# Attention over a 64 x 64 image: the next head's preparation placed inside the present head's last block, in the maxima's PSUM banks

## Chip, cores and metric

The kernel runs on one core of one Trainium2 chip. The metric is device time in microseconds (us) of one execution. The profiled execution is a further one, recorded by the hardware profiler; its span runs from the first to the last instruction of the core. The TensorE clock that the chip grants has two levels, 1.2 and 2.4 GHz; the profile gives it as a share of the higher (0.50 and 1.00).

## What is computed

Two layers on `x` of shape 2 x 256 x 64 x 64, each `x = x + layer(group_norm(x))`. Layer 0 is attention with relative position logits, layer 1 a Mamba block. Only layer 0 is touched by the change:

```python
qkv = einsum('bchw,oc->bohw', x, qkv_w)            # 4 heads, 64 wide
attn = einsum('bnd,bdm->bnm', q, k) * SCALE + pos_embed_rel(q, height_rel, width_rel)
attn = softmax(attn, axis=-1)                      # 4096 x 4096 per head
out = einsum('bnm,bmd->bnd', attn, v)
```

The position term is the sum of a height part (query column, key row) and a width part (query row, key column); each is a product of `q` with a window of 64 of 127 relative vectors.

## The kernel before

`attention_layer` runs, for each of two images, group norm, the values of all heads (kept in DRAM as `v_rows`), and then four heads in a loop: eight heads in all. Work on five engines is ordered by hand: each engine has a program of its own, and semaphores join them. SP and POOL issue the transfers (SP from its queue, POOL from its own).

**A head's preparation.** The keys and queries of all 4096 positions come from 8 projection units of TensorE (512 positions each, two matmuls in fp32, L563), into the four score banks in turn (`unit_bank`). ScalarE (ACT) copies the scaled key's high part to the lower half of `k_hl` (L361) and the query to `q_all` (L362); VectorE (DVE) forms the key's low part in the upper half of `k_hl` (L431). Then 8 width units follow (8 matmuls of 64 x 64 each, L572), all with their outputs on partitions 64 to 127; ACT copies a unit to the upper half of `w_all` (L365), and after it DVE copies it to the lower half (L435). POOL sends the high keys from `k_hl` on to `k_pos` and `k_row` (L294), in two halves.

**Maxima.** Softmax subtracts a bound per query: the maximum over the keys of the scores with the width part, by key row, plus the height part. For one block of 512 queries that takes 32 matmuls (L591) into the two banks of `mx`, each followed by a DVE reduction (L446); then DVE adds the heights and reduces again (`query_max`, L454, L456), ACT makes the rows to subtract (`less_max`, L380), TensorE turns them (`turn`, L598), ACT and DVE read them back as an operand of the scores (`r_hi` L387, `r_lo` L460).

**Blocks.** A head has 8 blocks of 512 queries (`NB`), a block 16 groups of 256 keys (`NG`). In group g TensorE makes two score tiles: `scores` L606, L607 and, in 8 of 16 groups, L610 for the width part; in the groups of `ADD` DVE adds the width part from `w_all` instead (`add_width`, L466). ACT takes the exponential (L405), POOL sums it (L318, L322), and TensorE weighs the values with it two groups later (`weigh`, L620, two column halves). Four buffers hold exponentials (`RP`). Beside this, block i readies block i + 1: its maxima at groups 0 to 10 (`MAX_AT`), `query_max` at 11, `turn` at 13, `r_lo` at 15. The last two weighings of a block, its totals (L630), their spread (L638) and the normalising (L484, L487) run in the next block.

**Heads.** `main_blocks` calls `body` with `before` and `after`, which say whether there is a block before and after. Block 0 has none before, block 7 none after: it finishes its own weighing and totals, and the next head begins with its preparation. First maxima, height logits (`height_logits`, L581) and the operands of blocks 0 and 1 (`first_operands`, `other_operand`, L336 to L345) are made between heads too. SP loads all values of a head (L252) when the last head's weighing is done.

## Times and profile before

| | us |
|---|---|
| median of 3 runs | 6477.51 (6474.32 to 6482.48) |
| the profiled execution | 6472.15 |
| its span | 6470.4 |
| of it up to the first exponential of head 0 | 151.7 |
| four heads of image 0, from the first to the last exponential | 1951.2 |
| from there to the first exponential of image 1 | 148.9 |
| four heads of image 1 | 1953.7 |
| the second layer | 2264.9 |

A row of the view by windows has a stretch of the span (from : to) and its length, then the busy time, with the count of instructions in brackets, of TensorE (PE), its weight loads (PEld), DVE, ACT and POOL, then the granted clock (PEclk), the transfers' share and GB/s. A view of lines gives groups of like instructions with their mean length and the idle time before them. In a timeline a row begins with its start; several like rows are merged, with their count.

### The profile page before, as it was taken

The numbers are of one execution on the slowest core, as the hardware profiler recorded it, in microseconds if no ns is written. First come the engines' busy times: TensorE is split into PE (matmuls) and PEld (weight loads), VectorE is DVE, ScalarE is ACT, GpSimd is POOL, SyncE is SP. The second block draws the span as 40 slices with busy tenths as digits, with TensorE's granted clock in tenths as the row PEclk, the third lists the DMA queues.
The fourth block names the chain that finished last, engine by engine and source line by source line (L and its number), as shares of the span: only waits on it lengthen the run. The fifth ranks groups of instructions, "written<-read, shape, count | busy, mean of one in ns | idle before, by whom it ended". The sixth has DMA issues, their size and how long they took to land. (4 is left out here: it accounts for less than half of the span.)

```text
span 6470.4 us, 70485 instructions
## 1 busy us (share of the span) xinstructions
PE 5835.4 (90%) x19664; PEld 2846.2 (44%) x19664; DVE 4488.5 (69%) x5065; ACT 2977.9 (46%) x4438; POOL 3980.2 (62%) x1771
## 2 busy tenths in 40 slices
PE   6998999999899699999999989969999999999997
PEld 4454455444554444445444455423333333333332
DVE  3665664665665466566466566538888888898889
ACT  2443444343444244344434344435565556655664
POOL 0764665566467076466556646726667766677666
PEclk8998998899899699899889989979999999999999
DMA  3001001000000200100100000022222222222222
GB/s 90 4 5 26 4 5 26 2 5 15 15 5 5 75 4 5 26 4 5 26 2 5 15 15 5 5 99 71 70 75 76 81 73 70 77 82 75 73 73 72
DMA packets 145710, 237.82 MB, mean 37 GB/s; under 512 B 53392, under 2 KB 54160, under 8 KB 140960
## 3 DMA queue, kind: packets, MB, share of 16 engines
q1 hardware_dynamic: 142416, 214.41, 10.9%
q0 software_dynamic: 2960, 19.47, 1.5%
q8 instruction: 147, 2.41, 0.2%
q14 instruction: 187, 1.53, 0.1%
HBM read 191.35 MB, written 25.69 MB: 34 GB/s over the span
## 5 line engine op out<-in xcount | busy, mean ns | idle before, releaser
L322 POOL TENSOR_TENSOR a_p_sum<-a_p_sum,a_probs 128x1024 f32<-128x1024 f32 x896 | 2135.6, 2383 | 830.6 <-ACT a_probs L405 789.7
L405 ACT ACTIVATE a_probs<-a_scores 128x1024 f32<-128x1024 f32 x1024 | 1042.0, 1024 | 1971.2 <-DVE a_scores L466 1060.4
L446 DVE TENSOR_REDUCE a_col_max<-a_mx 128x8 f32<-128x512 f32 x2048 | 1347.8, 686 | 599.1 <-PE a_mx L591 596.0
L953 POOL TENSOR_TENSOR m_work<-m_du,m_work 128x1024 f32<-128x1024 f32 x512 | 1217.3, 2389 | 549.6 <-DVE m_work L1102 433.9
L1127 DVE TENSOR_TENSOR_SCAN m_work<-m_da,m_state,m_work 128x512 f32<-128x512 f32 x1024 | 1255.5, 1267 | 98.9 <-ACT m_da L1053 90.2
L620 PE MATMUL a_oa<-a_probs,a_v 128*64 128x512 f32 x4096 | 1112.8, 622 | 9.9 <-ACT a_probs L405 6.1
L1223 PE MATMUL m_yp<-m_work,m_ident 128*128 128x512 f32 x2048 | 1051.1, 637 | 0.0
L606 PE MATMUL a_scores<-a_m_lo,a_k_hl 128*128 128x512 f32 x2048 | 922.2, 450 | 116.9 <-ACT a_probs L405 109.7
L591 PE MATMUL a_mx<-a_k_pos,a_m_hi 128*128 128x512 f32 x2048 | 899.7, 474 | 64.6 <-DVE a_col_max L446 51.9
L466 DVE TENSOR_TENSOR a_scores<-a_scores,a_w 128x1024 f32<-128x1024 f32 x512 | 622.6, 1226 | 390.0 <-PE a_scores L607 389.5
L607 PE MATMUL a_scores<-a_m_pos,a_k_row 128*128 128x512 f32 x2048 | 813.5, 397 | 0.0
L1053 ACT ACTIVATE m_da<-m_delta,m_a_neg 128x512 f32<-128x512 f32 x1024 | 681.0, 683 | 240.6 <-DVE m_work L1127 237.0
L606 PEld LDWEIGHTS a_scores<-a_m_lo,a_k_hl 128*128 128x128 f32 x2048 | 388.7, 190 | 827.9 <-ACT a_probs L405 518.4
L1102 DVE TENSOR_TENSOR m_work<-m_work,m_cb 128x1024 f32<-128x1024 f32 x512 | 616.8, 1205 | 112.0 <-DVE m_work L1127 60.5
L591 PEld LDWEIGHTS a_mx<-a_k_pos,a_m_hi 128*128 128x128 f32 x2048 | 412.4, 202 | 415.7 <-DVE a_col_max L446 359.8
L1223 PEld LDWEIGHTS m_yp<-m_work,m_ident 128*128 128x128 f32 x2048 | 355.9, 193 | 382.0 <-issue 381.7
L1216 PE MATMUL m_cb<-m_bc,m_pick 64*128 64x512 f32 x512 | 257.9, 504 | 189.1 <-DVE m_work L1102 173.6
L607 PEld LDWEIGHTS a_scores<-a_m_pos,a_k_row 128*128 128x128 f32 x2048 | 391.1, 191 | 47.1
L610 PE MATMUL a_scores<-a_m_w,a_x_twice 128*128 128x512 f32 x1024 | 406.4, 397 | 0.0
L318 POOL TENSOR_TENSOR a_p_sum<-a_probs 128x1024 f32<-128x1024 f32 x64 | 152.4, 2382 | 405.9 <-ACT a_probs L405 405.9
L1216 PEld LDWEIGHTS m_cb<-m_bc,m_pick 64*128 64x128 f32 x512 | 95.3, 186 | 602.9 <-DVE m_work L1102 347.3
L620 PEld LDWEIGHTS a_oa<-a_probs,a_v 128*64 128x64 f32 x4096 | 203.9, 135 | 323.2 <-issue 270.9
(141 smaller groups left out, 5212.9 us busy)
## 6 DMA issues: line engine op xcount, KB each, us to landing
m_work<-b_rows SPq DMA_DIRECT2D x512, 256.0 KB, 3.2
a_xn<-x SPq DMA_DIRECT2D x2, 4096.0 KB, 16.4
v_rows<-a_probs SPq DMA_DIRECT2D x128, 64.0 KB, 1.8
a_v<-v_rows SPq DMA_DIRECT2D x8, 1024.0 KB, 7.0
a_x_res<-x SPq DMA_DIRECT2D x64, 128.0 KB, 2.7
a_k_pos<-a_k_hl POOLq DMA_DIRECT2D x16, 512.0 KB, 4.3
a_k_row<-a_k_hl POOLq DMA_DIRECT2D x16, 512.0 KB, 7.0
x<-a_x_res SPq DMA_DIRECT2D x64, 128.0 KB, 2.3
```

What stands on the lines that cost most here:

```text
L322: nc.gpsimd.tensor_tensor(p_sum[:, sl, :, :], p_sum[:, sl, :, :], probs[:, g % RP, :, :], ALU.add).then_inc(sum_pool, 1)
L405: nc.scalar.activation(probs[:, g % RP, :, :], sc[:, g % 2, :, :], ACT.Exp).then_inc(exp_act, 1)
L446: nc.vector.tensor_reduce(col_max[:, qt, c * 8:(c + 1) * 8], mx[:, k % 2, :].rearrange("p (y x) -> p y x", x=WW), AX.X, ALU.max).then_inc( ...
L466: nc.vector.tensor_tensor(sc[:, g % 2, :, :], sc[:, g % 2, :, :], w_all[:, bass.ds(i * QB, QB)].unsqueeze(1).to_broadcast([P, GK, QB]), AL ...
L591: nc.tensor.matmul(mx[:, k % 2, :], m_hi[:, sl, qt * P:(qt + 1) * P], k_pos[:, c * 512:(c + 1) * 512], start=True, stop=True).then_inc(mx_ ...
L606: nc.tensor.matmul(sc[:, g % 2, j, :], k_hl[:, keys], m_lo[:, sl, :], start=True, stop=False)
L607: mm = nc.tensor.matmul(sc[:, g % 2, j, :], k_row[:, keys], m_pos[:, sl, kt // (NKT // 2), :], start=False, stop=(g in ADD))
L620: mm = nc.tensor.matmul(oa[j * D:(j + 1) * D, :], v_all[:, g * GK + j, :], probs[:, g % RP, j, :], start=(g == 0), stop=(g == NG - 1))
L953: nc.gpsimd.tensor_tensor(h[:, st % HR, :, :], du[:, q, 2 * pair:2 * pair + 2, :], b_all[:, st % BR, :].unsqueeze(1).to_broadcast([P, 2, T ...
L1053: nc.scalar.activation(da[:, da_bank(i, q), :], delta[:, q, 2 * pair + j, :], ACT.Exp, scale=a_neg[:, 2 * pair + j, n:n + 1]).then_inc(da_ ...
L1127: nc.vector.tensor_tensor_scan(h[:, st % HR, j, :], da[:, da_bank(i, q), :], h[:, st % HR, j, :], state[:, k, n:n + 1], ALU.mult, ALU.add) ...
L1223: mm = nc.tensor.matmul(yp[:, j, :], ident[:, :], hc[:, slot, j, :], start=(n == 0), stop=(n == NS - 1))
```

## The change

The keys' high part now goes straight into `k_pos`, where the maxima read it, and the low part into the upper half of a doubled query tile (`q_both`); three POOL transfers then bring both to `k_hl` and `k_row`. Preparation units use the two banks of `mx` (`prep_bank`) and no longer the score banks, and there are 4 width units of 16 matmuls in place of 8 of 8: neighbouring matmuls write partitions 0 to 63 and 64 to 127. ACT reads the lower and DVE the upper half of such a bank, and each writes it to both halves of `w_all`.

The loop over heads is cut into first, middle and last (`all_heads`). In a last block that has a next head (`after == 3`), the next head H + 1 is readied between the groups: projection units two to a group at g 0 to 3, width units one to a group at g 4 to 7, first operands at 7, heights at 8, maxima at 8 to 12 (6, 6, 7, 7, 6), low parts on POOL at 10 and 11, `query_max` and `less_max` at 13, `turn` and `r_hi` at 14, `r_lo` and the second heights at 15. In that block, and in the last block of a last head, TensorE adds the width part in all 16 groups. The next head's block 0 then runs as any block with one before it. Keys' first half goes over at g 10 of the last block, the second at g 1 of the next head's first; values likewise by halves.

```diff
-PREP_UNITS = 16
+PREP_UNITS = 12
-        q_all = sb("a_q", [D, L])
+        q_both = sb("a_q", [P, L])
+        q_all, k_low = q_both[0:D, :], q_both[D:P, :].bitcast(F32R)
+        UNIT_AT = {0: (0, 1), 1: (2, 3), 2: (4, 5), 3: (6, 7), 4: (8,), 5: (9,), 6: (10,), 7: (11,)}
+        LEAD_FIRST, LEAD_HEIGHT, LEAD_OTHER, LEAD_LOW, LEAD_SECOND = 7, 8, 8, (10, 11), 10
+        LEAD_COUNT = {8: 6, 9: 6, 10: 7, 11: 7, 12: 6}
+        LEAD_QUERY, LEAD_LESS, LEAD_TURN, LEAD_R_HI, LEAD_R_LO, LEAD_NEXT, LEAD_KEYS = 13, 13, 14, 14, 15, 15, 10
+        def prep_bank(u):
+            return mx[:, u % 2, :]
-            body(NB // 2 - 1, 1, 2, 0)
+            body(NB // 2 - 1, 1, 2, 0 if last else 3)
+        def all_heads(e, head):
+            head(0, True, False)
+            with e.Fori(1, HEADS - 1) as h:
+                head(h, False, False)
+            head(HEADS - 1, False, True)
...
+                        values_in(h + 1, 0, H * NB * NG + (NB - 1) * NG + NG // 2)
...
+                    def keys_over(H, part, scored):
+                        pool.wait_ge(prep_act, H * PREP_ACT + 8 * part + 8)
+                        pool.wait_ge(prep_dve, H * PREP_DVE + 4 * part + 4)
+                        pool.wait_ge(score_mm, scored)
+                        for dst, src in ((k_hl[0:D], k_pos[0:D]), (k_row[0:D], k_pos[0:D]), (k_hl[D:P], k_low)):
+                            pool.dma_start(dst[:, keys], src[:, keys]).then_inc(k_in[part], 16)
...
+                        if u < 8:
+                            nc.scalar.activation(k_pos[0:D, cols], prep_bank(u)[0:D, :], ACT.Copy, scale=SCALE).then_inc(prep_act, 1)
+                            nc.scalar.activation(q_all[:, cols], prep_bank(u)[D:P, :], ACT.Copy).then_inc(prep_act, 1)
+                        else:
+                            for side in range(2):
+                                nc.scalar.activation(width_rows(0, u, side), prep_bank(u)[0:D, :].rearrange("p (x y) -> p x y", x=8),
...
+                            width = not (near and g in ADD)
...
+                            if after == 3:
+                                for u in UNIT_AT.get(g, ()):
+                                    unit(H + 1, u)
+                                if g == LEAD_HEIGHT:
+                                    height_logits(B + 1, 0, B)
+                                if g == LEAD_TURN:
+                                    turn(B + 1)
+                                if g == LEAD_NEXT:
+                                    pe.wait_ge(rh_dve, B + 2)
+                                    height_logits(B + 2, 1, B)
```

How instructions stand now is shown at three places; a bracket names the semaphores that the row waits for. First TensorE in group 1 of a last block, before (L606 to L610 scores, L620 weighing):

```order
L606 MATMUL a_scores<-a_m_lo,a_k_hl 128x512 [waits a_exp_act]
L607 MATMUL a_scores<-a_m_pos,a_k_row 128x512
L610 MATMUL a_scores<-a_m_w,a_x_twice 128x512
L606 MATMUL a_scores<-a_m_lo,a_k_hl 128x512
L607 MATMUL a_scores<-a_m_pos,a_k_row 128x512
L610 MATMUL a_scores<-a_m_w,a_x_twice 128x512
L616 REGISTER_ALU
L620 MATMUL a_oa<-a_probs,a_v 64x512 [waits a_exp_act]
```

and now, from the weighing of that group on (L667 a projection unit):

```order
L722 MATMUL a_oa<-a_probs,a_v 64x512 [waits a_exp_act]
L722 MATMUL a_oa<-a_probs,a_v 64x512
L657 ISA
L658 ISA [waits a_prep_act]
L667 MATMUL a_mx<-a_xn,a_w_head 128x512 [waits a_prep_dve]
L667 MATMUL a_mx<-a_xn,a_w_head 128x512
L657 REGISTER_ALU
L658 REGISTER_ALU [waits a_prep_act]
```

Two units stand behind the weighing, each waiting for the readers of the bank two units back. Second, TensorE from width unit 11 in group 7 to the first maxima in group 8 (L673 the unit, L693 a maximum):

```order
L673 MATMUL a_mx<-a_q,a_wrel 64x64 [waits a_prep_dve]
L673 MATMUL a_mx<-a_q,a_wrel 64x64 x15
L707 REGISTER_ALU
L708 MATMUL a_scores<-a_m_lo,a_k_hl 128x512 [waits a_exp_act]
L709 MATMUL a_scores<-a_m_pos,a_k_row 128x512
L712 MATMUL a_scores<-a_m_w,a_x_twice 128x512
L689 ISA
L693 MATMUL a_mx<-a_k_pos,a_m_hi 128x512 [waits a_lo_dve,a_first_act]
L708 MATMUL a_scores<-a_m_lo,a_k_hl 128x512
```

One score tile stands between the last width unit and the first maximum, which waits for operands that ACT makes from that unit. Third, TensorE where the next head's block 0 begins:

```order
L683 MATMUL a_mi<-a_hrel,a_q_blk 128x65 [waits a_out_dve,a_first_act]
L683 MATMUL a_mi<-a_hrel,a_q_blk 128x65 x3
L238 UNCONDITIONAL_BRANCH
L238 ISA
L722 MATMUL a_oa<-a_probs,a_v 64x512 [waits a_exp_act]
L722 MATMUL a_oa<-a_probs,a_v 64x512
L766 REGISTER_ALU
L767 ISA [waits a_lo_dve]
L768 ISA [waits a_blk_act]
L770 ISA [waits a_low_pool]
L707 ISA [waits a_k_in0]
L708 MATMUL a_scores<-a_m_lo,a_k_hl 128x512 [waits a_exp_act]
```

Where the weighing's end, totals and a new head's preparation stood, the scores of the next head follow after one late weighing and four waits.

## Rows read from the trace of the kernel before

**Rows 1.** The page, part 2: busy tenths of TensorE and its clock, 40 slices.

```profile
PE   6998999999899699999999989969999999999997
PEclk8998998899899699899889989979999999999999
```

**Rows 2.** Windows: last block's first score to next head's block 1, six of them; sum.

```profile
531.09:708.94 177.85, 155.94 (x601) 86.59 (x601) 88.80 (x117) 68.17 (x92) 79.33 (x40) 0.81 0.10 22
1041.48:1221.08 179.60, 157.16 (x601) 87.33 (x601) 88.82 (x117) 68.16 (x92) 78.42 (x39) 0.80 0.09 22
...
sum 1071.14, PE 938.78 PEld 521.30 DVE 532.92 ACT 409.02 POOL 474.47; mean PE 156.46 PEld 86.88 DVE 88.82 ACT 68.17 POOL 79.08
```

**Rows 3.** Windows, the first of these stretches in parts, and one middle block.

```profile
531.09:574.90 43.81, 42.57 (x176) 20.14 (x176) 13.46 (x14) 17.31 (x17) 38.28 (x17) 1.00 0.03 7
574.90:585.40 10.50, 5.54 (x24) 5.05 (x24) 2.93 (x5) 1.28 (x1) 2.59 (x2) 0.58 0.02 5
585.40:602.50 17.10, 16.36 (x32) 6.94 (x32) 4.78 (x7) 8.87 (x15) 1.06 (x2) 0.86 0.55 141
602.50:619.90 17.40, 14.33 (x128) 14.17 (x128) 8.84 (x9) 8.74 (x9) 1.02 (x2) 0.64 0.34 68
619.90:648.50 28.60, 24.12 (x40) 10.92 (x40) 21.15 (x33) 5.74 (x10) 2.52 (x2) 0.50 0.00 1
648.50:657.30 8.80, 3.87 (x16) 3.36 (x17) 2.92 (x5) 3.56 (x9) 0.00 (x0) 0.50 0.00 0
657.30:708.94 51.64, 49.16 (x185) 26.01 (x185) 34.73 (x44) 22.67 (x31) 33.86 (x16) 0.95 0.00 1
763.79:819.21 55.42, 51.95 (x218) 27.46 (x217) 38.27 (x51) 23.68 (x32) 38.34 (x18) 1.00 0.02 6
```

**Rows 4.** Windows: a last block's group, width on TensorE or DVE; around a middle block's turn.

```profile
538.96:541.56 2.60, 2.60 (x12) 1.25 (x10) 0.00 (x0) 1.93 (x2) 1.26 (x1) 1.00 0.02 6
563.58:565.72 2.14, 2.14 (x11) 0.87 (x9) 1.25 (x2) 1.03 (x1) 2.06 (x2) 1.00 0.00 0
...
1034.10:1037.50 3.40, 3.40 (x14) 2.18 (x11) 1.01 (x1) 3.04 (x6) 2.26 (x2) 0.51 0.00 0
```

**Rows 5.** Timeline, weight loads of two successive passes of a projection unit.

```profile
591.40 0.19 PEld L563 LDWEIGHTS a_scores<-a_xn,a_w_head 128*128 128x128 f32 x1 [0.24 <-issue]
...
591.83 0.19 PEld L563 LDWEIGHTS a_scores<-a_xn,a_w_head 128*128 128x128 f32 x1 [0.24 <-issue]
```

**Rows 6.** Timeline, TensorE in a last block: a weighing, then the totals.

```profile
540.55 1.08 PE L620 MATMUL a_oa<-a_probs,a_v 128*64 128x512 f32 x4
...
544.16 1.95 PE L630 MATMUL a_mi<-a_ones,a_p_sum 128*128 128x1 f32 x16
```

**Rows 7.** Lines between heads, 574.9 to 657.3: count, busy us, mean ns, idle before.

```profile
L572 PE MATMUL a_scores<-a_q,a_wrel 64*64 64x64 f32 x128 | 14.3, 284 | 1.6 <-DVE a_k_hl L431 1.6
...
L365 ACT ACTIVATE a_w<-a_scores 64x512 f32<-64x512 f32 x8 | 8.2, 1019 | 7.6 <-PE a_scores L572 7.6
L435 DVE COPY a_w<-a_scores 64x512 f32<-64x512 f32 x8 | 8.2, 1019 | 8.5 <-ACT a_w L365 8.5
...
L338 ACT ACTIVATE a_m_hi<-a_w 64x512 fp32r<-64x512 f32 x2 | 1.3, 626 | 0.0
```

**Rows 8.** Timeline, DVE in a middle block: two maxima reduced back to back.

```profile
880.52 1.29 DVE L446 TENSOR_REDUCE a_col_max<-a_mx 128x8 f32<-128x512 f32 x2 [0.23 <-PE a_mx L591]
```

**Rows 9.** Timeline, end of a middle block: heights added, maxima subtracted, turned.

```profile
1026.48 3.21 DVE L454 TENSOR_TENSOR a_row_sum<-a_rh,a_col_max 64x256 f32<-64x256 f32 x2
...
1032.36 2.57 ACT L380 ACTIVATE a_r_less<-a_rh,a_q_max 64x128 f32<-64x128 f32 x8
...
1035.22 1.97 PE L598 MATMUL a_mx<-a_ident,a_r_less 128*128 128x128 f32 x8
```

**Rows 10.** The page, part 6: transfers; KB each, median us from issue to landing.

```profile
a_v<-v_rows SPq DMA_DIRECT2D x8, 1024.0 KB, 7.0
...
a_k_row<-a_k_hl POOLq DMA_DIRECT2D x16, 512.0 KB, 7.0
```

More of the change, by code:

```diff
@@ L209, in unit_bank, with width_rows, main_blocks @@
             return sc[:, (u % 4) // 2, u % 2, :]
-        def main_blocks(e, body):
-            body(0, 0, 0, 2)
-            body(0, 1, 1, 2)
+        def prep_bank(u):
+            return mx[:, u % 2, :]
+        def width_rows(half, u, side):
+            x0 = 16 * (u - 8) + 8 * half
+            return w_all[side * D:side * D + D, :].rearrange("p (y x) -> p x y", x=WW)[:, x0:x0 + 8, :]
+        def main_blocks(e, body, first, last):
+            body(0, 0, 0 if first else 2, 2)
+            body(0, 1, 2, 2)
             with e.Fori(1, NB // 2 - 1) as ii:
@@ L303, in low_parts @@
                         pool.wait_ge(low_pool, 2 * B + 1 + n)
-                    low_parts(H * NB, 0, 0, 0, H * NB * NG)
-                    low_parts(H * NB, 0, 0, 1, H * NB * NG)
+                    if first:
+                        for part in range(2):
+                            keys_over(H, part, H * NB * NG)
+                        low_parts(H * NB, 0, 0, 0, H * NB * NG)
+                        low_parts(H * NB, 0, 0, 1, H * NB * NG)
                     def body(ii, sl, before, after):
@@ L323, in body @@
                                                         ALU.add).then_inc(sum_pool, 1)
-                    main_blocks(pool, body)
+                    main_blocks(pool, body, first, last)
+                all_heads(pool, head)
         @block.scalar
@@ new lines, in units_done @@
+                    def units_done(H):
+                        act.wait_ge(prep_act, H * PREP_ACT + PREP_ACT)
+                        act.wait_ge(prep_dve, H * PREP_DVE + PREP_DVE)
+                        stand_apart(act, passed)
+                    if first:
+                        for u in range(PREP_UNITS):
+                            take_unit(H, u)
+                        units_done(H)
+                        first_operands(H, 0, 0)
+                        for n in range(BLK_ACT):
+                            other_operand(0, 0, n)
@@ L398, in body @@
                         for g in range(NG):
-                            if g in ADD:
-                                act.wait_ge(add_dve, added(B, g))
+                            if after in (1, 2) and g in ADD:
+                                act.wait_ge(add_dve, added(H, i, g))
                             else:
@@ L413, in body @@
                                 first_operands(H, i + 2, sl)
-                    main_blocks(act, body)
+                            if after == 3:
+                                for u in UNIT_AT.get(g, ()):
+                                    take_unit(H + 1, u)
+                                if g == LEAD_FIRST:
+                                    units_done(H + 1)
+                                    first_operands(H + 1, 0, 0)
+                                if g == LEAD_OTHER:
+                                    for n in range(BLK_ACT):
+                                        other_operand(0, 0, n)
+                                if g == LEAD_SECOND:
+                                    first_operands(H + 1, 1, 1)
+                    main_blocks(act, body, first, last)
+                all_heads(act, head)
         @block.vector
@@ L518, in body @@
                             invert_totals(B + 1)
-                            normalise(B + 1, i, sl)
-                    main_blocks(dve, body)
+                            normalise(B + 1, sl)
+                    main_blocks(dve, body, first, last)
+                all_heads(dve, head)
         @block.tensor
@@ L599, in turn, with scores @@
                         mm.then_inc(tr_mm, 1)
-                    def scores(B, g, j, sl):
+                    def scores(B, g, j, sl, width):
                         kt = g * GK + j
@@ L653, in body, with late @@
                         B = H * NB + i
+                        opens = isinstance(i, int) and i == 0
+                        near = after in (1, 2)
+                        def late(g):
+                            weigh(B - 1, NG - 2 + g)
+                        if opens and before:
+                            late(0)
                         pe.wait_ge(lo_dve, B + 1)
@@ L691, in body @@
                             spread(B + 1)
-                    main_blocks(pe, body)
+                    main_blocks(pe, body, first, last)
+                all_heads(pe, head)
 def mamba_layer(nc, x1, out, b_rows, w_to, b_to, w_in, conv_w, conv_b, w_x, w_dt, b_dt, a_log, d_skip, w_out, w_from, b_from,
```

264 lines of the change are left out of this document (148 added, 116 removed).

## Prediction

> **What bounds the kernel now.** The page first: TensorE is at 90% or more in most slices, and its slices fall to 6, 8 or 9 at the same places at which the granted clock falls to 8 or 9 [rows 1]. So time is to be looked for at those places: the changes of head. Then windows over them [rows 2]: from the first score of a head's last block to the first score of the next head's block 1 pass 177.85 to 179.60 us; the six changes of head within an image take 1071.1 us together, 178.5 each (two of the six rows stand there, and their sum). The clock over such a stretch is 0.80 or 0.81. Then the parts of one stretch [rows 3]: 43.8 us of a last block, then 82.4 us (574.90 to 657.30) in which no score of any block is made, then block 0 in 51.6. In those 82.4 us TensorE is busy 64 us, but DVE 41, ACT 28 and POOL 7, one row added to the next: there the three wait for each other in a chain, from 619.90 on at the lower clock. A middle block takes 55.4 us with TensorE at 51.9 and DVE at 38.3: in a block TensorE's order is the bound, and POOL, DVE and ACT have room.
>
> **What the change does to a change of head.** The 82.4 us go; what was done in them comes into the last block, between scores. I add that block up group by group on TensorE, since everything new stands in its order.
>
> Groups 0 to 3: a group with the width part on TensorE takes 2.60 us [rows 4], four take 10.4. A projection unit is four passes 0.43 apart [rows 5], 1.71; eight are 13.7. Its readers, two ACT copies and one DVE instruction, have the time of the other unit and a group's scores. At group 2 the weighing waits for DVE to take the previous block's result, behind the key parts: about 1.0 by my reckoning of DVE's order. Together **25.1**.
>
> Groups 4 to 7: 10.4 again, the totals 1.95 [rows 6], their spread about 1.0 (eight such passes where the totals have sixteen). Then four width units. 128 passes of the old units took 14.3 us [rows 7], 0.11 each, so a unit of 16 matmuls, 32 passes, takes 3.52 if they go as before. But neighbours now write different halves of the partitions, and no row shows such small matmuls so. The nearest row is the weighing, which is laid out in the same two halves: its four passes of 512 columns take 1.01 us to the next instruction on TensorE [rows 4, 6], where four of the projections' passes take 1.71. So halves do run side by side there. I take full overlap, 1.76 a unit, 7.0 together, and keep 3.52 as the other end; nothing lies outside, as more than two at a time has no place. Together **20.4**. A unit's readers need 2.04 on ACT and as much on DVE (two copies of 1.02 [rows 7]) beside an exponential: they fit into a group of 4.4.
>
> The hand-over in group 8: the first maximum waits for three operands (0.63 each [rows 7]) that ACT makes after its copies from unit 11: 2.04 + 1.9 + 0.2 for wakings, less 0.7 for the one score tile that stands between. **3.4** of idle TensorE.
>
> Groups 8 to 12: 32 maxima with two banks. Two reductions back to back take 1.29 [rows 8]; after its last maximum of a group TensorE does the weighing and the next score tile, and DVE is idle for about 1.4 of that. Six maxima a group come to 5.35 (four waited for at 0.65 each, 1.0 weighing, two score tiles of 0.7, 0.3 for the first ones), seven to 6.0; the five groups 28.0, and the heights 1.0. **29.0**. DVE's own work in them, 32 x 0.65 = 20.8, is the lower end.
>
> Groups 13 to 15 up to the next head's first score: 3 x 2.60; the turn, 1.0 at the higher clock (1.97 at the lower [rows 4, 9]); a wait for it of 1.4, since the heights are added in 3.2 where POOL is busy and the subtraction takes 2.57 [rows 9]; second heights 1.0; the late weighing 1.0. **12.2**. Reading the turned rows back, 1.0 on ACT and 1.2 on DVE, lies under the last group, the heights and the late weighing.
>
> That makes **90.1** for the last block. Block 0 becomes a block like the others, 55.4 [rows 3], with the late weighing counted already: **54.4**. To this 3.0 for the clock: TensorE is idle before group 8's maxima and before the turn, and around a middle block's turn the lower level was granted for 3.4 us [rows 4]; twice that at half pace is 3. And 1.0 for a branch between heads that now lies in the stream. Together **148.5** against 178.5: **30.0 less** a change of head, 180 for six.
>
> **Edits off that path.** An image's first head is still prepared ahead of its scores. There the width units now take the longer of 1.76 and of their readers, 2.04 and a waking, with two banks: 4 x 2.2 = 8.8 for 14.3, less 1.2 for projections that run against two banks in place of four: **4.3 less**, twice. If passes do not overlap it is 0. In the last block of a last head eight groups go from 2.14 to 2.60 [rows 4], 3.7 more; the end waits less for POOL, which is behind now by a wait that I put at 1.2: **2.5 more**, twice. POOL issues six key transfers a head where it issued four, about 0.5 us each; behind them stand its sums, and behind those, four groups later, the exponentials: POOL has 38 us of work in a last block [rows 3] that becomes 90 long, and at the next head's group 1 it is 1.6 late in a block in which it idles 17. The keys' first half leaves five groups before block 0, its second half seven before it is read, 20 us or more, where 512 KB land in 7.0 [rows 10]; a half of the values is 512 KB as well, with eight groups of time on SP. These cost nothing, and would cost their 7 us if they were issued late; in SP's order they stand behind stores that end at group 6.
>
> **The sum.** 180 + 8.6 - 5.0 = 183.6 less. The profiled execution took 6472.15 us; the median of the runs is 5.4 above it. 6472.2 - 183.6 + 5.4 = 6294.0.
>
> **Rivals.**
>
> *Width units that do not overlap.* For it: 64 columns are short beside 512, and no row tells what sets their 0.11, the array or the issuing. Against it: the weighing's halves. Price: 1.76 more for each of 24 units and no gain at the images' starts, 42.2 + 8.6, **6344.8**. The Trainium skill's page "TensorE: Matmul & The Clock Gate", in the part on packing small matmuls, says that a weight load overlaps matmuls in flight only when its row group differs; both halves here read partitions 0 to 63, so by it the units would go at the old pace, and the time would be this rival's. The weighing's rows speak against it, for long passes. Chance 0.25.
>
> *The chain of the first bound is not hidden.* Heights, subtraction, turn and reading back took 8.8 us with nothing beside them, from 648.50 to 657.30 [rows 3], of which I count 2.4. If the four waits at the next head's first score end last, up to 6.4 a change of head come back: 38, **6332**. For it: in [rows 9] DVE's part was 3.2 where POOL was busy. Against it: three groups stand between the last maximum and that score. Chance 0.10.
>
> *A fuller overlap.* DVE without idle time over the maxima, no loss of clock: 7.2 + 3 a change of head, 61 in all, **6233**. Chance 0.06, since TensorE's order forbids most of it.
>
> *The lower clock for the whole last block: slower.* Width units alone did not hold the higher level: in 602.50 to 619.90 the clock fell to 0.50, and the 28.6 us of maxima behind it ran at 0.50 throughout [rows 3]. Both now stand in one block of which they are a third of TensorE's work. If they pull the level down and it stays down from group 0 to 15, a pass of 512 columns takes twice as long: 1.9 more for each of 16 groups, 1.7 for each of 8 projection units, 0.14 for each maximum, 4 for totals, turn and heights, in all 53 us more, which makes it 201 against 178.5: 23 slower for each of six; 6477.5 + 138 - 3.6 is **6612**. It decides where more than 30 of those 53 come, that is where over half of the block runs at 0.50. Against it: scores and weighings stand in every group, and blocks with these hold 1.00 [rows 3]. Chance 0.03.
>
> That nothing overlaps, because a wait in TensorE's order holds the scores back, is covered by the second and fourth: every wait is for readers that are at most two units behind.
>
> **How the numbers follow.** Forecast 0.56, width units at the old pace 0.25, chain not hidden 0.10, fuller overlap 0.06, slower 0.03. The likeliest gives 6294. The range takes in the second and third cases with some loss of clock beside them (30 us) and, below, two thirds of the fuller overlap (40 us): 6255 to 6375. A measurement of this kernel can tell 0.2%, 13 us, from no change. All cases but the last are far beyond that: faster 0.96, same 0.01, slower 0.03.
>
> **What would show it.** In the new profile: no stretch of 80 us without scores between heads inside an image; from a last block's first score to block 1's, 148 us (156 by the first rival, 155 by the second); width units of 1.8 us (3.5); in group 8 an idle time of TensorE of 3.4 that ends with ACT; in groups 9 to 12 maxima ended by DVE's reductions; the clock of the stretch above 0.95. A stretch of 175 or more, or a clock below 0.8 in the last block, would make the forecast wrong.

## The result and the profile after

The changed kernel takes 6314.4 us (median of 4 runs, 6306.3 to 6320.9), the kernel before beside it 6480.0 (6474.3 to 6490.0): a ratio of 0.9741, with 0.9727 to 0.9756 as its 95% interval. The forecast was 6294, the range 6255 to 6375. The profiled execution took 6312.2 (span 6310.1, clock 0.957), 160 less than the profiled execution of before.

The slices of the page first, in answer to [rows 1]:

```profile
PE   6999999999997899999999999789999999999997
PEclk8999999999999799999999999889999999999999
```

The dips at the six changes of head inside an image are gone, from TensorE and from its clock. Those that are left, in the first, in the 13th and 14th and in the 26th and 27th slice, are the starts of the two images and the way into the second layer, which are no changes of head. Then the windows over the changes of head, from a last block's first score to the next head's block 1, in answer to [rows 2] (columns as there):

```profile
526.16:677.87 151.71, 140.37 (x619) 76.53 (x617) 79.31 (x109) 67.28 (x91) 80.29 (x41) 0.93 0.14 33
1008.85:1159.12 150.27, 138.78 (x618) 74.85 (x616) 79.25 (x109) 67.30 (x91) 81.26 (x42) 0.95 0.15 34
...
2543.47:2689.69 146.22, 134.52 (x618) 72.75 (x616) 79.29 (x109) 67.32 (x91) 79.43 (x41) 0.99 0.15 34
...
sum 905.17, PE 835.49 PEld 451.47 DVE 475.75 ACT 403.63 POOL 482.83; mean PE 139.25 PEld 75.24 DVE 79.29 ACT 67.27 POOL 80.47
```

The six take 905.2 where they took 1071.1, 150.9 each for 178.5. TensorE is busy 139 of the 151. The length follows the last column but two: 146.2 at a clock of 0.99, 150.3 at 0.95, 151.7 at 0.93.

Where the 160 us of the two profiled executions come from: changes of head 166.0 less, the first image's start 5.5 less, its first block 0.5 less, the way from image 0 to image 1 0.2 less (188.3 to 188.0, from the first score of head 3's last block to the first score of head 4). Against it stand 3.0 more in the last block of the last head, 3.4 more in the middle blocks and 5.5 more behind the last score. These 5.5 have two parts: attention ends 5.1 sooner behind its last score (DVE's last addition 9.2 behind it, where it was 14.3), and the second layer, code that the change does not touch, takes 10.6 more. Its windows, before and after:

```profile
4216.68:6470.40 2253.72, 2022.05 (x4296) 777.36 (x4296) 1912.55 (x1687) 1287.73 (x2154) 1509.30 (x641) 0.96 0.24 77
```

```profile
4045.82:6310.10 2264.28, 2036.05 (x4296) 782.11 (x4296) 1912.35 (x1687) 1287.59 (x2154) 1504.72 (x641) 0.95 0.25 76
```

The parts of the fourth of these changes, which has the least of the lower clock: groups 0 to 3, 4 to 7, 8, 9 to 12, 13 to 15 with the late weighing, and block 0 (in answer to [rows 3]):

```profile
2543.47:2568.89 25.42, 23.87 (x74) 11.02 (x73) 6.76 (x10) 13.22 (x19) 11.43 (x5) 1.00 0.00 1
2568.89:2590.01 21.12, 21.12 (x195) 14.81 (x193) 8.83 (x11) 11.81 (x13) 8.14 (x4) 1.00 0.03 7
2590.01:2601.39 11.38, 7.38 (x27) 4.03 (x25) 6.03 (x8) 7.19 (x10) 3.72 (x2) 0.85 0.01 2
2601.39:2625.07 23.68, 20.69 (x67) 9.83 (x67) 17.54 (x28) 5.76 (x7) 13.62 (x9) 1.00 0.38 89
2625.07:2635.91 10.84, 10.72 (x52) 5.72 (x50) 2.81 (x5) 6.65 (x12) 6.54 (x3) 1.00 0.01 2
2635.91:2689.69 53.78, 50.73 (x214) 27.34 (x212) 37.32 (x49) 22.68 (x31) 35.98 (x20) 1.00 0.22 50
```

TensorE is idle in three places: 1.55 in group 2, 4.0 in group 8, 3.0 over groups 9 to 12. The timeline of TensorE names what ends the idle time in group 2 (first row), and in group 8 (last row), behind width unit 11 and the next score tile:

```profile
2558.72 1.08 PE L722 MATMUL a_oa<-a_probs,a_v 128*64 128x512 f32 x4 [1.55 <-DVE a_weighed L562]
...
2588.09 1.98 PE L673 MATMUL a_mx<-a_q,a_wrel 64*64 64x64 f32 x32
2590.01 0.50 PE L708 MATMUL a_scores<-a_m_lo,a_k_hl 128*128 128x512 f32 x1
...
2594.34 0.79 PE L693 MATMUL a_mx<-a_k_pos,a_m_hi 128*128 128x512 f32 x1 [3.36 <-ACT a_m_hi L389]
```

A width unit of 32 passes takes 1.92 to the next instruction (2588.09 to 2590.01), 0.06 a pass where 128 passes of before took 0.11 each [rows 7]. The first maximum waits 3.36 for ACT's operands.

The lower clock, in three stretches of 3.4 us: in group 5 of the second change, in group 8 of the second and of the fourth:

```profile
1041.10:1044.50 3.40, 3.40 (x8) 1.84 (x10) 2.04 (x2) 2.78 (x3) 0.00 (x0) 0.50 0.00 0
1061.60:1065.00 3.40, 3.04 (x8) 1.74 (x6) 1.98 (x3) 1.92 (x3) 0.79 (x1) 0.50 0.00 0
2594.20:2597.60 3.40, 2.93 (x6) 1.82 (x6) 1.41 (x3) 1.21 (x3) 0.00 (x0) 0.50 0.00 0
```

The second and third begin where the idle time of group 8 ends. The first stands behind the totals and a width unit, and TensorE has no idle time from the start of group 4 on.

The end of the chain, in answer to [rows 9]: heights added, maxima subtracted, turned.

```profile
2624.97 0.87 DVE L541 TENSOR_TENSOR a_row_sum<-a_rh,a_col_max 64x256 f32<-64x256 f32 x2
...
2627.81 2.58 ACT L445 ACTIVATE a_r_less<-a_rh,a_q_max 64x128 f32<-64x128 f32 x8
2627.94 2.39 POOL L371 TENSOR_TENSOR a_p_sum<-a_p_sum,a_probs 128x1024 f32<-128x1024 f32 x1 [3.02 <-ACT a_probs L471]
...
2630.44 1.09 PE L700 MATMUL a_mx<-a_ident,a_r_less 128*128 128x128 f32 x8
```

The additions take 0.87 where they took 3.21, since POOL is idle beside them (the 3.02 in its row), and the turn has next to no idle time ahead of it (0.1). Last the transfers of the page, in answer to [rows 10]:

```profile
a_v<-v_rows SPq DMA_DIRECT2D x16, 512.0 KB, 4.8
a_k_hl<-a_k_pos POOLq DMA_DIRECT2D x16, 512.0 KB, 4.7
a_k_row<-a_k_pos POOLq DMA_DIRECT2D x16, 512.0 KB, 7.1
a_k_hl<-a_q POOLq DMA_DIRECT2D x16, 512.0 KB, 9.2
```

They land in 4.7 to 9.2 us, and no score of a next head waits for one.

### The profile page after: what moved, and what is told of

Read it like the earlier page. It is cut to its first block and busy times, and to the rows that moved or that the text cites. A ratio compares the mean times of both kernels' runs of the same rounds, so it can differ in the third digit from the quotient of the medians.

```text
span 6310.1 us, 70489 instructions
## 1 busy us (share of the span) xinstructions
PE 5748.7 (91%) x19792; PEld 2778.5 (44%) x19792; DVE 4411.5 (70%) x5001; ACT 2973.3 (47%) x4432; POOL 3985.0 (63%) x1787
## 5 line engine op out<-in xcount | busy, mean ns | idle before, releaser
L693 PE MATMUL a_mx<-a_k_pos,a_m_hi 128*128 128x512 f32 x2048 | 859.2, 448 | 90.2 <-DVE a_col_max L533 56.9
L553 DVE TENSOR_TENSOR a_scores<-a_scores,a_w 128x1024 f32<-128x1024 f32 x448 | 544.1, 1226 | 266.9 <-PE a_scores L709 266.6
L693 PEld LDWEIGHTS a_mx<-a_k_pos,a_m_hi 128*128 128x128 f32 x2048 | 399.0, 195 | 410.9 <-DVE a_col_max L533 328.7
L712 PE MATMUL a_scores<-a_m_w,a_x_twice 128*128 128x512 f32 x1152 | 458.3, 398 | 0.0
```

The lines of the kernel that those rows point to most:

```text
L693: nc.tensor.matmul(mx[:, k % 2, :], m_hi[:, sl, qt * P:(qt + 1) * P], k_pos[:, c * 512:(c + 1) * 512], start=True, stop=True).then_inc(mx_ ...
```

## The experiments

Ten kernels ran, each beside the kernel before on the same chip. "Last block" is the mean, over the six changes of head, from a last block's first score to the next head's first score, from the profile. The runs of one kernel spread by 14 to 42 us from the lowest to the highest, so differences of some us are read from the trace.

| run | median, us | ratio to before (95%) | last block, us |
|---|---|---|---|
| the kernel before | 6472.6 to 6480.0 | 1 | 126.9, with the preparation |
| the changed kernel | 6314.4 | 0.9741 (0.9727 to 0.9756) | 96.5 |
| e_units_serial | 6363.0 | 0.9836 (0.9813 to 0.9859) | 104.4 |
| e_between | 6428.4 | 0.9938 (0.9913 to 0.9962) | 120.3, with the preparation |
| e_handover | 6268.8 | 0.9683 (0.9662 to 0.9704) | 89.3 |
| e_spread | 6262.0 | 0.9683 (0.9648 to 0.9718) | 88.6 |
| e_weave | 6237.1 | 0.9630 (0.9614 to 0.9646) | 85.7 |
| e_take_last | 6268.9 | 0.9686 (0.9671 to 0.9701) | 87.4 |
| e_all | 6222.9 | 0.9621 (0.9604 to 0.9639) | 84.0 |
| e_mid | 6212.1 | 0.9592 (0.9578 to 0.9605) | 84.1 |
| e_late | 6267.3 | 0.9678 (0.9655 to 0.9701) | 89.8 |
| e_best | 6195.6 | 0.9552 (0.9531 to 0.9573) | 81.9 |

**Does the alternation make the width units short?** (e_units_serial)

```diff
-                            for j in range(8):
-                                for half in range(2):
+                            for half in range(2):
+                                for j in range(8):
```

> A width unit's 16 matmuls go half by half: first the eight that write partitions 0 to 63, then the eight of 64 to 127, so neighbours no longer write different halves. Nothing else differs from the changed kernel (6314.4 us). If the alternation is what makes a unit take 1.7 us, a unit takes 3.5 (32 passes of 0.11), its readers (2.04 and a waking) stay shorter than that, and the time rises by 1.8 for each of 24 units in last blocks, 43, and by up to 8.6 at the two starts of images: 6355 to 6366. If the passes take 0.053 each in any order (the old 0.11 came from the waiting for banks), units stay at 1.7 and the time within 10 us of 6314.

It took 6363.0, inside the bounds of the first theory. TensorE's timeline, a width unit and the next score:

```profile
3105.97 3.32 PE L673 MATMUL a_mx<-a_q,a_wrel 64*64 64x64 f32 x32
3109.23 0.50 PE L708 MATMUL a_scores<-a_m_lo,a_k_hl 128*128 128x512 f32 x1
```

3.26 to the next instruction for 1.92: the order of the halves is what makes a unit 1.34 shorter. Its direct price is 1.34 x 24 = 32 us. The last blocks grew by 48 (626.6 for 578.8 in sum): the rest is more of the lower clock (0.87 to 0.90 for 0.87 to 0.98) and a longer group 8 (13.7 for 12.1 on the mean).

**Layout or placing?** (e_between)

```diff
-            head(0, True, False)
-            with e.Fori(1, HEADS - 1) as h:
-                head(h, False, False)
-            head(HEADS - 1, False, True)
+            with e.Fori(0, HEADS) as h:
+                head(h, True, True)
```

> The new layout of units, keys and values without the placing: every head is a first and a last one, so it is prepared between heads as before the change, in the two maxima banks, and its own last block has nothing beside it. If the gain comes from the placing, little of it stays: each of eight heads starts 5.5 us sooner (measured at the first image's start) and ends 3.0 later (all 16 groups with the width part on TensorE, measured at the last heads), 20 us less than the kernel before, 6460, with 6445 to 6480 as bounds; the clock between heads is at 0.5 again. If it comes from the layout, the time is within 30 us of 6314.

It took 6428.4, 44 less than the 6472.6 of before beside it where 13 to 20 were expected, and below the bounds of 6445 to 6480: most of the gain is the placing's, but the layout alone brings twice what I gave it. From a last block's last score to the next head's first score pass 77.6 for 86.9. Width units take 8.4 for 14.3, near the 8.8 of the prediction; another 4.2 lie ahead of the first projection (10.8 after the last score for 15.1), and projections in two banks take 0.7 more. The timelines of that piece, first of the kernel before (totals, their spread, first projection):

```profile
577.62 3.57 PE L630 MATMUL a_mi<-a_ones,a_p_sum 128*128 128x1 f32 x16 [2.74 <-POOL a_p_sum L322]
...
581.48 1.97 PE L638 MATMUL a_mi<-a_ident,a_rec 128*64 128x128 f32 x8 [0.28 <-DVE a_rec L479]
...
585.50 1.19 PE L563 MATMUL a_scores<-a_xn,a_w_head 128*128 128x512 f32 x1 [2.06 <-issue]
```

and of this kernel:

```profile
574.49 1.95 PE L731 MATMUL a_mi<-a_ones,a_p_sum 128*128 128x1 f32 x16 [0.90 <-POOL a_p_sum L369]
...
576.71 1.12 PE L739 MATMUL a_mi<-a_ident,a_rec 128*64 128x128 f32 x8 [0.28 <-DVE a_rec L564]
...
581.05 1.19 PE L665 MATMUL a_mx<-a_xn,a_w_head 128*128 128x512 f32 x1 [3.22 <-issue]
```

A last block with all its width parts on TensorE is 2.7 longer to its last score on the mean, but POOL is less behind at its end (0.90 of waiting for 2.74), and the totals and their spread run at the higher clock (1.95 and 1.12 for 3.57 and 1.97). So this edit, costed at 2.5 more, costs nothing: from the last block's first score to the first projection pass 53.6 where 55.1 passed.

**What is the hand-over worth?** (e_handover)

```diff
-        UNIT_AT = {..., 4: (8,), 5: (9,), 6: (10,), 7: (11,)}
-        LEAD_FIRST, ... = 7, ...
+        UNIT_AT = {..., 4: (8, 9), 5: (10,), 6: (11,)}
+        LEAD_FIRST, ... = 6, ...
```

> Width units one group earlier: 8 and 9 in group 4, 10 in 5, 11 in 6; group 7 has none, and the first operands are made in group 6. The maxima stay in groups 8 to 12. By my theory the idle time before the first maximum (3.4 us) goes, and with it the half clock that follows (3.4 us at 0.5, which costs 1.7): 4 to 5 less a change of head, less 1 for the second unit in group 4 waiting for readers, 6289 to 6296 in all. The rival says that reductions are the bound of groups 8 to 12 anyway: DVE's 32 x 0.65 only start sooner and TensorE waits for them instead, so that g 8 shrinks but g 9 to 12 do not; then too the 3.4 are saved, but the low clock stays, 6300. If ACT's copies hold the units in groups 4 to 6 instead (two units 4.1 and an exponential 1.0 in a group), the time is 6310 or more.

It took 6268.8, some 38 less by the ratios where 18 to 25 were expected. Windows over its six last blocks, up to the next head's first score:

```profile
528.06:616.67 88.61, 82.41 (x404) 44.69 (x404) 41.87 (x60) 44.61 (x60) 43.33 (x22) 1.00 0.12 26
...
sum 536.03, PE 498.11 PEld 270.38 DVE 251.55 ACT 267.61 POOL 263.84; mean PE 83.02 PEld 45.06 DVE 41.92 ACT 44.60 POOL 43.97
```

and over those of the changed kernel:

```profile
526.16:623.20 97.04, 88.31 (x406) 48.43 (x404) 42.00 (x60) 44.59 (x60) 43.42 (x22) 0.91 0.10 24
...
sum 578.75, PE 525.98 PEld 284.38 DVE 251.67 ACT 267.54 POOL 264.75; mean PE 87.66 PEld 47.40 DVE 41.94 ACT 44.59 POOL 44.13
```

7.1 less a block. TensorE's busy time falls by 4.6 of it with the same matmuls: that is the clock, which now stands at 0.96 to 1.00. Its idle time falls by 2.5: the 3.4 of group 8 are gone, 0.9 are back in other waits. From group 8 on one stretch at the lower clock is left in the six blocks where there were ten, one of them of 20.5 us and one of 13.7; in groups 4 and 5 there are three for five, which makes 0.6 of the 7.1. So an idle time of 3.4 cost nearly twice its length. The third theory falls: in group 4, which now has two units and takes 8.46, TensorE has no idle time, so ACT's copies do not hold it.

**Do fewer maxima to a group help?** (e_spread)

```diff
-        UNIT_AT = {..., 4: (8,), 5: (9,), 6: (10,), 7: (11,)}
-        LEAD_COUNT = {8: 6, 9: 6, 10: 7, 11: 7, 12: 6}
+        UNIT_AT = {..., 4: (8, 9), 5: (10, 11)}
+        LEAD_COUNT = {7: 5, 8: 6, 9: 6, 10: 5, 11: 5, 12: 5}
```

> Width units two to a group in groups 4 and 5, first operands in group 5, maxima over six groups, 7 to 12 (5, 6, 6, 5, 5, 5) in place of five. If DVE's reductions bind where six or seven stand in a group (5.35 to 6.2 us a group) and less where five do (2.6 of TensorE's own, three waits of 0.65 and 0.3, 4.7), groups 7 to 12 take 30 for the 41 of groups 7 to 12 now, and groups 4 and 5 take 2 x 1.7 more, 0.5 less in 6: 8 us less a change of head, 6266, with 6255 to 6285 as bounds. The rival (TensorE waits for reductions one by one wherever they stand, 0.65 each) gives no more than the kernel whose units are one group earlier.

6262.0 is inside the bounds, but not by my theory: the last block is 88.6, only 0.8 under the kernel before it, which keeps five groups of maxima. A group of five takes 4.93, of six 5.62, of seven 6.2: each maximum adds 0.6 to 0.7, about a reduction, and leaving one out of a group saves that much and adds it elsewhere. The rival was right. TensorE's timeline shows also that the hand-over is back in part, at the first maximum in group 7:

```profile
2565.58 0.50 PE L693 MATMUL a_mx<-a_k_pos,a_m_hi 128*128 128x512 f32 x1 [1.16 <-ACT a_m_hi L389]
```

**Is it DVE's work or TensorE's order that sets these groups?** (e_weave, on e_handover)

```diff
                         nc.tensor.matmul(sc..., k_hl[:, keys], m_lo...)
+                        if between and j == 1:
+                            between()
                         mm = nc.tensor.matmul(sc..., k_row[:, keys], m_pos...)
+                        if between and j == 0:
+                            between()
...
-                            some_max(len(ks))
+                            some_max(1 if weave else len(ks))
                             if g >= 2:
                                 weigh(B, g - 2)
+                                some_max(len(ks))
```

> On the kernel whose width units are one group earlier (6268.8 beside 6472.6 before; groups 8 to 12 of a last block took 31.4 us), only TensorE's order in groups 8 to 12 differs: a first maximum after two matmuls of the first score tile, one after the first matmul of the second tile, one after that tile, the weighing, and then the rest, in place of one between the tiles and all others ahead of the weighing. If a group of six costs 5.62 because DVE has nothing to reduce while TensorE does its weighing and next score tile (1.4 of idle time a group), DVE's own 32 x 0.65 = 20.8 and the heights set these groups: 24 to 26 for 31.4, 5.5 to 7 less a change of head, 33 to 42 in all (6227 to 6236 beside that 6472.6). If the wait from a matmul over its reduction back to TensorE is what costs, in any order, groups of six stay at 5.6 and the time within 8 us.

It took 6237.1: 34 less by the ratios, and 21.8 less in the six last blocks (514.3 for 536.0 in sum), 3.6 each where 5.5 to 7 were expected. The time alone would speak for the first theory in full, but a third of the 34 lies outside the last blocks. DVE's timeline in group 9 of the changed kernel, and then of this one:

```profile
2601.49 0.43 DVE L527 COPY a_rh<-a_mi 128x260 f32<-128x260 f32 x1 [1.35 <-PE a_mi L683]
2602.63 0.69 DVE L533 TENSOR_REDUCE a_col_max<-a_mx 128x8 f32<-128x512 f32 x1 [0.71 <-PE a_mx L693]
2603.56 3.26 DVE L533 TENSOR_REDUCE a_col_max<-a_mx 128x8 f32<-128x512 f32 x5 [0.23 <-PE a_mx L693]
```

```profile
2564.66 0.43 DVE L527 COPY a_rh<-a_mi 128x260 f32<-128x260 f32 x1 [0.34 <-PE a_mi L683]
2565.55 2.06 DVE L533 TENSOR_REDUCE a_col_max<-a_mx 128x8 f32<-128x512 f32 x3 [0.46 <-PE a_mx L693]
2568.35 1.29 DVE L533 TENSOR_REDUCE a_col_max<-a_mx 128x8 f32<-128x512 f32 x2 [0.75 <-PE a_mx L693]
```

With all maxima ahead of the weighing, DVE has nothing to reduce during the weighing, the heights and the next tile (1.35 + 0.71 beside a copy of 0.43); woven, that is 0.34 + 0.46, and 0.75 are lost behind the group's own weighing. A group of six falls from 5.62 to 4.90. So the order was the larger part, and two banks do not carry DVE over a weighing of 1.0.

**Two smaller waits** (e_take_last, on e_handover): the block before is taken at group 1, and DVE adds width parts in the last heads' last blocks again.

```diff
-                            if before and g == TAKE_AT:
+                            if before and g == (1 if after == 3 else TAKE_AT):
...
-                            width = not (near and g in ADD)
+                            width = after == 3 or g not in ADD
```

> On the kernel whose width units are one group earlier, two edits that the trace tells apart. DVE takes the weighed result of the block before at group 1 of a last block, ahead of the key parts of units 2 and 3: group 2 falls from 7.64 to 6.05, 1.6 a change of head, 9.5 in all; if the wait lies elsewhere (in ACT's copies), it stays at 7.64. And in a last head's last block DVE adds the width part in eight groups again: from first to last score 39.5 for 42.45. Two theories for what that is worth: 3.0 each, twice, if the end follows the last score at the same distance; nothing, or up to 1 lost each, if POOL's sums then are further behind, as in the kernel prepared between heads, where a block with the width part on TensorE was 3.0 longer and the first projection came 4.1 sooner after its last score. In all 6253 to 6261 beside 6472.6 before.

Its median, 6268.9, tells nothing apart from 6268.8. In the trace group 2 takes 6.03 for 7.64, so the wait was where the theory put it, and the six last blocks are 11.9 shorter in sum. The last heads' last blocks take 41.1 and 39.5 to their last score for 44.2 and 42.5, but from the first score of such a block to the next image's pass 186.4 where 186.2 passed. To DVE's last addition for the image it is 54.5 and 53.8 where 53.4 and 51.7 passed. So the second theory holds, with 1 and 2 us lost where it had up to 1. The four traces in which DVE adds the width part there (before, e_take_last, e_all, e_mid) have 53.8 to 54.5 for this stretch, the eight in which TensorE does it 51.7 to 53.4.

**Together** (e_all, on e_handover):

> The three edits together (woven maxima, result taken at group 1, width part by DVE in last heads' last blocks) on the kernel whose width units are one group earlier. They lie in different groups, so they add: a last block of 89.3 less 6.2 less 1.6 is 81.5, and the time 6268.8 - 37 - 9.5 - 3 = 6219, 0.961 of before (6210 to 6232). If the clock falls again because TensorE now reaches the turn sooner and waits for it, 2 to 3 a change of head come back, 6235.

6222.9, inside the bounds, and a last block of 84.0 where 81.5 was expected: the 2.5 that e_weave had brought less than expected. No wait of more than 0.12 came at the turn.

**The woven order in every block** (e_mid: the condition is `after` in place of `after == 3`):

> As the run before it, and the woven order in all blocks that ready another one, 56 of them, three maxima in a group. A middle block takes 55.4 with TensorE at 51.9, and two of its three maxima stand one behind the other ahead of the weighing. If their banks' wait makes the 3.5 of idle time, a middle block falls by up to 2 (to 53.4), 112 in all, 6107; if that idle time comes from the addition of the width part on DVE, which stands between the first reduction and the other two, the order on TensorE changes nothing or costs some (the second maximum then holds the second score tile, and so the addition): 6219 or more, up to 60 above.

6212.1. The eight heads' blocks 1 to 6 take 2632.7 in the trace for 2656.1, 0.5 a block where the first theory had 2. TensorE's idle time in them did not fall (3.33 a block for 2.95). So in middle blocks it does not come from the order of the maxima; what sets it was not tried.

**How much room has the chain?** (e_late, on e_handover)

```diff
-        LEAD_COUNT = {8: 6, 9: 6, 10: 7, 11: 7, 12: 6}
-        LEAD_QUERY, LEAD_LESS, LEAD_TURN, LEAD_R_HI, ... = 13, 13, 14, 14, ...
+        LEAD_COUNT = {9: 6, 10: 6, 11: 7, 12: 7, 13: 6}
+        LEAD_QUERY, LEAD_LESS, LEAD_TURN, LEAD_R_HI, ... = 14, 14, 15, 15, ...
```

> How much room the chain to the next head's first score has (second rival of the prediction, priced there at up to 6.4 a change of head). On the kernel whose width units are one group earlier, the 32 maxima stand one group later, in groups 9 to 13; heights are added and maxima subtracted at 14, turn and reading back at 15, so two groups are left where three were. From the last reduction the chain needs 3.2 + 2.6 + 1.0 + 1.0 + 1.2 = 9.0; two groups, the second heights and the late weighing cover 7.2. By my theory 1 to 2.5 of it now show, as a wait ahead of the turn in group 15 and ahead of the next head's first score: a last block of 90.5 to 92 for 89.3, 7 to 15 more in all. By the rival, that the four waits at the first score take what the chain has, up to 6.4 show, 95.7 a block, 38 more in all. No change (89.3) would say that POOL leaves DVE more room here than in a middle block.

A last block of 89.8, 0.5 more. The chain in the timeline (heights added, subtraction, POOL's next sum, turn):

```profile
2605.54 0.87 DVE L541 TENSOR_TENSOR a_row_sum<-a_rh,a_col_max 64x256 f32<-64x256 f32 x2
...
2608.39 2.58 ACT L445 ACTIVATE a_r_less<-a_rh,a_q_max 64x128 f32<-64x128 f32 x8
2608.53 2.38 POOL L371 TENSOR_TENSOR a_p_sum<-a_p_sum,a_probs 128x1024 f32<-128x1024 f32 x1 [3.04 <-ACT a_probs L471]
...
2611.03 1.09 PE L700 MATMUL a_mx<-a_ident,a_r_less 128*128 128x128 f32 x8
```

Group 15 grows from 4.61 to between 6.76 and 8.90; the turn of 1.0 has moved into it from group 14, which falls from 3.63 to 2.60, so that 1.1 to 1.2 of waiting shows in four of the six, and 2.9 and 3.3 in two. These two are the second and the fifth change, at which the loop over the middle heads goes back. There TensorE stands still for 2.12 ahead of the late weighing, in a time for which the profile shows no wait, and the clock falls behind it:

```profile
1089.58 1.56 PE L722 MATMUL a_oa<-a_probs,a_v 128*64 128x512 f32 x4 [2.12 <-issue]
```

Group 8 without maxima and the five groups with them take 1.0 less where the clock stays up, which pays for much of it. The additions take 0.87 again. So with three groups behind the last maximum the chain is hidden, and one group less costs little: the second rival's 6.4 are not in it.

**The best version** (e_best, on the changed kernel: woven maxima in all blocks, the result taken at group 1, and this table, with the maxima of group 7 behind its weighing):

```diff
+        UNIT_AT = {..., 4: (8, 9), 5: (10, 11)}
+        LEAD_COUNT = {7: 4, 8: 6, 9: 6, 10: 6, 11: 5, 12: 5}
```

> Woven maxima in all blocks, result taken at group 1, width units two to a group at 4 and 5, maxima over six groups, 7 to 12 (4, 6, 6, 6, 5, 5), those of group 7 behind its weighing, so that two groups of TensorE's work cover ACT's operands. Against the woven kernel with maxima in five groups (last block 83.4 to 84.5): group 5 takes 7.2 for 5.8, group 6 2.6 for 4.5, group 7 5.0 for 2.6, groups 8 to 12 25.0 for 27.9: 1.7 less, a last block of 82, 10 in all, 6202 beside 6473 before (0.958). If the first maximum waits for operands all the same, group 7 takes 6.5 and nothing is won.

6195.6, 4.5% under the kernel before and by the ratios 1.9% under the changed one. Windows over its last blocks:

```profile
2474.26:2555.90 81.64, 78.67 (x406) 44.51 (x404) 42.68 (x60) 44.35 (x60) 44.43 (x23) 0.98 0.12 28
...
sum 491.26, PE 472.88 PEld 267.13 DVE 256.36 ACT 266.21 POOL 265.02; mean PE 78.81 PEld 44.52 DVE 42.73 ACT 44.37 POOL 44.17
```

The block takes 81.9 where 82 was expected. Group 7 takes 4.8, so the first maximum does not wait for ACT's operands. TensorE is busy 78.8 of 81.9 us: the block is as long as its own work, within 3 us.

## Why the prediction held, and which of its terms were off

The mechanism was the one forecast: the 82 us without scores are gone, the last block carries the preparation, and the steps show where they were said to, but for the wait at the turn, most of the branch, and the cost at the last heads' ends. The time came out 20 above the forecast, by these terms (us a change of head; the fourth change is the one with the least of the lower clock):

| step | forecast | fourth change | mean of six |
|---|---|---|---|
| groups 0 to 3 | 25.1 | 25.4 | 25.4 |
| groups 4 to 7 | 20.4 | 21.1 | 22.3 |
| group 8 | 9.7 | 11.4 | 12.1 |
| groups 9 to 12 | 22.7 | 23.7 | 25.8 |
| groups 13 to 15, late weighing | 12.2 | 10.8 | 10.9 |
| block 0 | 54.4 | 53.8 | 54.4 |
| clock, branch | 4.0 | in the rows above | in the rows above |
| sum | 148.5 | 146.2 | 150.9 |

That a change of head misses by no more than 2.4 is in part luck: the clock (3.4 more than forecast), the maxima (1.0) and the width units (0.6) stand against 2.4 that were put in for the turn and the branch and hardly came.

- *The lower clock* is the term that was mis-sized: 3.0 forecast. One less the granted clock, times the length, gives 8.7, 4.8, 4.8, 1.8, 4.8 and 13.3 over the six last blocks, 6.4 on the mean. I had reckoned twice 3.4 us at half pace, one of them at the turn; there was none at the turn. They came behind group 8's idle time (3.4 us in four blocks, 13.7 and 20.5 in two), again in group 10 or 11 of four blocks, and in group 4 or 5 of five, where TensorE was not idle at all. So one sign failed too: the clock from the last block's first score to block 1 was to be above 0.95, and was 0.93 and 0.91 in two of the six.
- *The hand-over* was right: 3.36 for 3.4, ended by ACT's operands. That it draws the clock down behind it belongs to the term above; e_handover shows both together to be worth 6.5 of its 7.1.
- *Width units*: full overlap was right, 1.92 to the next instruction for 1.76, 0.6 more a block. The first rival falls, and e_units_serial shows that the short units come from the alternating halves. The Trainium skill's page "TensorE: Matmul & The Clock Gate", in its part on packing, would have had the units at the old pace, since both halves read the same rows; the trace does not agree, 0.06 a pass for 0.11. The same part lists a speed-up of 2.38 for three column tiles at once; the trace agrees that columns can be packed so, with 3.26 / 1.92 = 1.7 for two halves.
- *Maxima*: groups 9 to 12 took 1.0 more than forecast at the full clock: 5.62 a group of six and 6.2 a group of seven for 5.35 and 6.0. The cause read from the rows (DVE idle for 1.4 a group over the weighing and the next tile) is borne out by e_weave, which took away 0.7 of the 1.4.
- *The wait for the turn* (1.4) did not come: I took the additions at 3.2 where POOL is busy [rows 9], and POOL was idle beside them. With it the second rival falls; e_late shows the room. *The branch* (1.0) lies in the way of two changes of the six, the second and the fifth, where the loop over the middle heads goes back. There group 15 with the late weighing takes 4.76 and 4.98; in the others it takes 4.61 or 4.62, which is 2.60, the heights' 1.0 and the weighing's 1.0.
- *The wait in group 2* was 1.55 for 1.0, behind the key parts as said.
- *The images' starts and the last heads*: 4.3 less twice and 2.5 more twice were forecast, 3.6 less in sum; the profile has 8.3 less (5.5, 0.5 and 0.2 less, 3.0 more, and 5.1 less from the last score to the end of attention). The price of 2.5 had the wrong sign: a last head's last block is 3.0 longer, but from its first score to DVE's last addition for the image pass 52.6 and 51.7 where 53.8 passed both times. Between the images little of this and of the shorter width units is left (0.2 less), because other pieces are longer in this execution, the projections 16.9 for 14.0.
- *Outside the sum*: the span of the profiled execution fell 23 us short of the forecast of 183.6 less. The six changes of head make 14.0 of it, and 14.0 lie in middle blocks (3.4) and in the second layer (10.6), code that did not change; the starts and ends above give 4.7 back.
- *The slower rival* does not show: the granted clock over a last block was 0.87 at the lowest. *The fuller overlap* (6233) was reached, but only by TensorE's order and the hand-over being changed too.

## What to carry to other kernels

Work that a chain of engines does alone is worth placing into a block whose engines have room, and its gain can be summed group by group from rows of the old trace; what this sum missed was the pace of the clock, most of all behind the one idle time that stayed, so a hand-over deserves a group of other work between producer and reader. Where two engines pass tiles through two banks, look first at what stands between the last of one group and the first of the next: moving matmuls past one weighing gained 3.6 us a block here, thinning out the groups 0.8. Small matmuls of which neighbours write to different halves of the partitions ran side by side here even with the same rows as input: 1.92 us a unit for 3.26.

## What the runs showed of the hardware

- The same two additions on DVE take 0.87 us with POOL idle and 3.21 beside POOL's sums [rows 9]; POOL's row of that time stands below. In the whole trace of the kernel before, each of the 16 additions with no work of POOL's beside it takes 0.42, and the 112 others take 0.66 to 2.50.

```profile
1024.51 4.89 POOL L322 TENSOR_TENSOR a_p_sum<-a_p_sum,a_probs 128x1024 f32<-128x1024 f32 x2
```

- In all six last blocks of the changed kernel TensorE's idle time of 3.4 us was followed by 3.4 us or more at the clock's lower level. Without that idle time the level did not fall in groups 8 and 9 of any block (e_handover).
- The level also fell for 3.4 us where TensorE had not been idle, behind the totals and a width unit. The width unit is not needed for it: the kernel before has the same in group 5 of four blocks, with the totals alone and no idle time of TensorE from group 3 on up to it. The level did so in some blocks and not in others of one execution, with the same instructions; what decides it was not tried.
- The stretch from the last score to the end of the span, nearly all of it the second layer, which is the same code in all kernels, took from 2260 to 2290 us, at a clock of 0.96 and 0.94. First e_all, then e_handover, windows:

```profile
3959.90:6219.80 2259.90, 2022.39 (x4335) 780.08 (x4333) 1916.05 (x1693) 1289.93 (x2156) 1516.83 (x644) 0.96 0.24 76
```

```profile
3997.40:6287.90 2290.50, 2060.52 (x4336) 789.90 (x4335) 1916.20 (x1692) 1288.52 (x2155) 1508.61 (x643) 0.94 0.24 75
```

DVE, ACT and POOL do the same work within 8 us; TensorE's busy time differs by 38. Such spreads are why effects of 10 us were read from the trace here.
